# A post-layernorm transformer block on eight cores: one input piece moved within the load order, one copy moved within ScalarE's order

### What does this kernel compute?

```python
qkv = jnp.einsum('bsd,fd->bsf', x, W) + b
q, k, v = jnp.split(qkv, 3, axis=-1)
attn = jnp.einsum('bik,bjk->bij', q, k) / k.shape[-1]
attn = jax.nn.softmax(attn, axis=1)
x = _layernorm(x + jnp.einsum('bij,bjk->bik', attn, v))
h = jnp.einsum('bsd,fd->bsf', x, _ternary(W1)) + b1     # 256 -> 1024
h = jax.nn.gelu(h, approximate=False)
x = _layernorm(x + jnp.einsum('bsf,df->bsd', h, _ternary(W2)) + b2)
```

### What does the change do?

Two moves in program order; no work is added or taken away. On SyncE's queue the first piece of x^T (256 KB) is issued second, between the two halves of `wqk` (257 KB each), and the second half third. In ScalarE's list the copy of the first transposed half, `t_high(0)`, stands ahead of the normalisation of the fifth tile, `normalise(4)`.

```diff
-            for f in range(DC):
-                sp.dma_start(wqk[:, f, :], w_qk[f, :, :]).then_inc(wqk_loaded[f], 16)
+            sp.dma_start(wqk[:, 0, :], w_qk[0, :, :]).then_inc(wqk_loaded[0], 16)
             load_piece(0)
+            sp.dma_start(wqk[:, 1, :], w_qk[1, :, :]).then_inc(wqk_loaded[1], 16)
             load_piece(1)
             sp.dma_start(wv_raw[:], w_v).then_inc(wv_loaded, 16)
             load_piece(2)
...
             load_gelu()
             for k in range(3):
                 normalise(k)
+            t_high(0)
             normalise(4)
-            t_high(0)
             normalise(5)
             gelus([0])
```

### What does the profiler show before the change?

How to read it: one execution, slowest core, us unless ns; L and a number is a source line. 1 busy time by engine, 2 the same in 40 slices (tenths; PEclk the granted TensorE clock), 3 DMA queues, 4 the chain that set the end, 5 groups by cost and what they waited for, 6 DMA issues and landing times.

```text
span 102.4 us, 1618 instructions; the slowest of 8 cores (101.5 to 102.4 us)
## 1 busy us (share of the span) xinstructions
PE 96.0 (94%) x551; PEld 84.1 (82%) x551; DVE 78.1 (76%) x168; ACT 61.0 (60%) x103; POOL 32.9 (32%) x66
## 2 busy tenths in 40 slices
PE   5995999999999999999999999999999999999940
PEld 5885998788888888888888888788888989899930
DVE  1045495889999999998939986979988778694771
ACT  5024849899994999779400424448898456852021
POOL 0000000010522533355801835872292151405250
PEclk9999999999999999999999999999999999999997
DMA  2979999900000000000000000000000001100222
GB/s 64 186 206 343 308 298 354 305 18 0 0 3 0 0 0 3 6 0 0 0 0 0 0 0 6 3 0 0 0 0 0 0 6 50 53 3 1 102 102 102
DMA packets 2456, 6.46 MB, mean 63 GB/s; under 512 B 272, under 2 KB 784, under 8 KB 2192
## 3 DMA queue, kind: packets, MB, share of 16 engines
q1 hardware_dynamic: 2448, 6.36, 20.1%
HBM read 5.31 MB, written 1.05 MB: 62 GB/s over the span
## 4 chain that ended last, share of the span: by engine, by line
PE 73%; DMA 7%; DVE 6%; POOL 5%; issue 3%; ACT 2%; SPq 1%; POOLq 1%; DVEq 0%; ACTq 0%
PE psum L221 59%; DMA p_f<-in_x_t 7%; PE psum L380 7%; POOL rstd L905 3%; PE psum L379 3%; DVE stats L754 2%; DVE x L746 1%; DVE x1t_lo L788 1%; DVE x L736 1%; POOL shift L909 1%; PE psum L376 1%; POOL neg_mean L903 1%; PE psum L402 1%; SPq L195 1%; PE psum L293 1%
## 5 line engine op out<-in xcount | busy, mean ns | idle before, releaser
L380 PE MATMUL psum<-v_hl,p_hi 128*128 128x512 f32 x56 | 20.0, 395 | 0.0
L539 ACT ACTIVATE x<-x,shift,rstd 128x256 f32<-128x256 f32 x11 | 6.6, 602 | 22.1 <-POOL shift L909 22.1
L379 PE MATMUL psum<-v_hl,p_lo 128*128 128x256 f32 x56 | 15.7, 280 | 0.0
L891 POOL TENSOR_TENSOR v_scaled<-v_f,p_rsum 128x256 f32<-128x256 f32 x8 | 5.7, 718 | 26.7 <-DVE p_rsum L723 26.5
L556 ACT ACTIVATE p_f<-psum,column 128x512 f32<-128x512 f32 x16 | 10.8, 689 | 3.8 <-PE psum L221 3.8
L221 PE MATMUL psum<-xt_hi,g_lo 128*128 128x512 f32 x32 | 12.7, 396 | 0.0
L221 PE MATMUL psum<-xt_hi,g_hi 128*128 128x512 f32 x32 | 12.5, 391 | 0.0
L221 PE MATMUL psum<-xt_lo,g_hi 128*128 128x512 f32 x32 | 12.5, 391 | 0.0
L727 DVE TENSOR_TENSOR p_lo<-p_f,p_hi 128x1024 fp32r<-128x1024 f32 x8 | 11.9, 1485 | 0.5 <-ACT p_hi L529 0.5
L380 PEld LDWEIGHTS psum<-v_hl,p_hi 128*128 128x128 f32 x56 | 10.5, 188 | 2.1
L905 POOL TENSOR_TENSOR rstd<-mean_var,neg_half 128x1 f32<-128x1 f32 x16 | 9.8, 614 | 3.8 <-DVE mean_var L758 3.7
(11 more groups left out here) (106 smaller groups left out, 224.3 us busy)
## 6 DMA issues: line engine op xcount, KB each, us to landing
tern_raw<-in_w_t SPq DMA_DIRECT2D x2, 1024.0 KB, 12.0
x<-in_x SPq DMA_DIRECT2D x2, 512.0 KB, 14.3
out<-x SPq DMA_DIRECT2D x3, 256.0 KB, 2.4
wqk<-in_w_qk SPq DMA_DIRECT2D x2, 257.0 KB, 3.1
p_f<-in_x_t SPq DMA_DIRECT2D x2, 256.0 KB, 6.3
p_f<-in_x_t SPq DMA_DIRECT2D x1, 512.0 KB, 8.0
wv_raw<-in_w_v SPq DMA_DIRECT2D x1, 256.0 KB, 7.4
out<-x SPq DMA_DIRECT2D x2, 128.0 KB, 1.9
```

Of the source, the lines that this page charges most:

```text
L379: nc.tensor.matmul(*low, start=False, stop=False)
L380: last = nc.tensor.matmul(*high, start=False, stop=j == TILES - 1)
L539: nc.scalar.activation(x1[:, i, :], x1[:, i, :], ACT.Identity, bias=shift[:, k:k + 1], scale=rstd[:, k:k + 1]).then_inc(normed_act, 1)
```

### How fast was the old version?

| what | value |
|---|---|
| time, median of 2 runs | 104.86 us (103.78 to 105.94) |
| the profiled execution: its own time | 104.18 us |
| the profiled execution: span of the slowest core (core 5) | 102.4 us |
| spans of the other cores | 101.5 to 102.3 us |
| busy share: TensorE, VectorE, ScalarE, GpSimd | 94%, 76%, 60%, 32% |
| chain that ended last: TensorE, DMA, VectorE, GpSimd, ScalarE | 73%, 7%, 6%, 5%, 2% |

### Faster or slower?

New time over old: 1.036, so slower.

The changed kernel takes 108.44 us (107.5 to 109.13, 11 runs) against 104.62 us (103.78 to 108.11, 10 runs): 1.036 times the kernel before, 95% interval 1.030 to 1.042. It is slower, by about 3.8 us. I had forecast 104.7 us, no change.

The account below looks back on a forecast made before the run. TensorE was taken to bound the kernel; about +0.5 us at the start and -0.3 in the middle gave +0.2 us on runs near 104.5, so 104.7 us, range 103.5 to 106.0, with 0.91 for within 2%.

Parts of the forecast that it names:

- what bounds the kernel: Whole kernel: TensorE, busy 94% of the span, bounds it, so what moves the first G products moves the end.
- the operand's second half lands where x's piece did: At the start: M's second half lands near 7.0 us, where x's first piece did; x is unusable on TensorE until M stands.
- lateness alone is absorbed by later waits: After the start: first G product 1.0 to 1.4 us later, much falling into a wait, about 0.2 to 0.8 us left.
- The wait I counted on: TensorE's 1.01 us idle ahead of x's second piece at 10.00, claimed to absorb much of the first G product's delay.
- half of the eight passes that took 2.87 us, about 1.4 us: At the start: M's passes left after its second half lands; with 0.7 us more, first G product near 8.7 to 9.1 us.
- The strongest way to slower: At the start: operand as late as x's piece on slower cores, nothing absorbed, 1.4 us plus a further wait; 106.8 us, slower 0.07.
- The term in the middle: `t_high` no longer waits for the fifth tile's shift; low part starts at most 0.81 us earlier, gain 0.2 to 0.4 us.

### Why was the prediction wrong?

**The main cause.** The kernel became 3.6% (3.8 us) slower because TensorE, which had to wait for the late second half of M's operand, did its next work at half pace on most cores. With the changed load order kept and only that idle time filled by six dummy products, the kernel took 104.69 us, 1.007 of the kernel before, against 1.036: so the pace is worth about 3 us. With the load order alone the ratio was 1.045 (1.032 to 1.058), with ScalarE's order alone 0.991 (0.986 to 0.996), so nothing of the loss comes from ScalarE. As an estimate from these ratios: the load order costs 4.7 us, some 3.0 by pace and 1.6 by lateness (with what the dummies cost), and the move on ScalarE gives 0.9 back.

**Right: what bounds the kernel.** I said that TensorE bounds it and what moves the first G products moves the end. VectorE's first row maximum of the scores, which are worked out from G, started at 17.63 us before and 21.09 us after on core 0. From there to the end of the span the core took 102.3 - 17.63 = 84.7 us before and 105.4 - 21.09 = 84.3 us after. On the slowest core of the changed kernel (core 7) that maximum came 5.8 us later than before (23.04 against 17.23 us), and its span was 5.3 us longer. The whole loss lies ahead of that maximum.

**Right: the operand's second half lands where x's piece did.** I said near 7.0 us; its first reader started at 6.64 to 8.45 us on the eight cores, 7.4 us in the mean, against 5.05 before; x's first piece had its first reader at 7.0 us in the mean before. And nothing could be done with x before M stood.

**Partly right: lateness alone is absorbed by later waits.** I said that 0.2 to 0.8 us would be left of 1.0 to 1.4. The kernel before with six dummies between M's halves had its first G product 1.1 us later in the mean over the cores, and cost 0.5% of 104.4, some 0.5 us. With the changed load order and the gap filled, the first G product came 1.3 us later in the mean and the first row maximum 0.8 us. The time was 0.7 us above that of the kernel before, with the copy's gain of 0.35 us (by its rows) to 0.9 us (by its ratio) inside it. So the load order at full pace costs an estimated 1.1 to 1.6 us, more than I said. The wait I counted on, 1.01 us ahead of x's second piece, was core 5's; before the change core 7 had 0.45 us there, and on the other six the matmuls had none that the trace shows.

**Wrong: the step "half of the eight passes that took 2.87 us, about 1.4 us", with all after it at the pace of before.** On core 5, whose rows I used, the second half of M's operand came near when I said: its passes started at 7.51 us, where I had it land near 7.0. But they took 2.09 us and not 1.4, and from M's end (7.51 + 2.09 = 9.60) to the first G product went 11.38 - 9.60 = 1.78 us, where I had put 0.7. At full pace the four passes took 1.04 to 1.14 us, and that second stretch, which holds the small bias products, 0.87 us (core 1, with the gap filled). So the first G product came at 11.38 us, and I had expected it at 8.7 to 9.1; on the eight cores it came at 8.92 to 12.27.

I had laid durations from a TensorE without a break behind a wait of about 2 us. In the changed kernel its pace behind the wait was another, in two forms. On five of the cores the granted clock fell to 0.50: on core 0 after 1.98 us of idle time, and it stayed there for most of 7 us. From 7 to 15 us that core lost 2 x (0.30 + 0.50 + 0.50 + 0.41) = 3.4 us of full-clock time. On core 7 M's passes took 2.09 us for four on both sides of the idle 2.29 us, and the first four G passes 1.20 us where they had taken 0.72; it had not reached full pace before the wait, and kept half pace until about 16 us. Two cores ran G at 0.71 and 0.72 us and ended at 102.0 and 102.8 us: core 3, idle for 0.94 us, and core 4, which waited 0.90 us ahead of M and hardly at all between its halves. What decides whether a core is hit stays open: with the load order alone a core idle for 1.70 us kept its full pace and one idle for 0.37 us did not.

**Why it had to hit the time.** The metric is the slowest of eight cores. One core that loses its pace is enough, and here six of the eight ran their first G passes at 1.20 us and not 0.72.

**The strongest way to slower was named too small.** I put it at 106.8 us, with the operand late and nothing absorbing it; 108.44 was measured. It counted lateness only. On the slowest core the pace added to it: on core 7 M ended at 10.48 us instead of 6.9, and G's low part began at 17.95 instead of 12.16, so a delay of 3.6 us had grown to 5.8.

**The term in the middle.** I said 0.2 to 0.4 us gained from the copy on ScalarE. The stretch from the transposes to the first feed-forward product shrank from 4.37 to 4.02 us on core 5, and the kernel with that move alone was 0.4 to 1.4 us faster by its interval. The mechanism was as said, the size in the time somewhat larger.

**What could have been read beforehand.** The rows of before hold the two paces already: M's eight passes took 2.18 us on one core and 3.30 on another. (The warm-up's 12 passes took 2.93 us on every core; with the gap filled, twelve like them between M's halves took as little as 1.50.) A sum whose terms come from a TensorE at full pace needed the question whether the change opens a gap ahead of them. The Trainium skill's page "TensorE: Matmul & The Clock Gate", in its Part 1, says that the slow clock of 1.2 GHz is the default and that activity releases the 2.4 GHz. The trace agrees: 0.50 was granted after the idle time, and the same passes took 0.71 us with the gap filled and 1.20 without.

### What carries over to other kernels?

Before an input is moved back in a load queue, ask whether TensorE will stand idle for it in the first microseconds: there the price isn't the wait alone but the pace of the work behind it, here about 3 us, against an estimated 1.1 to 1.6 us for the lateness. If such a wait can't be avoided, a few dummy products in it are cheap (six cost 0.5%, 0.1 to 0.9%, in the kernel before, where they were of no use). A load that its consumer can't use until another has landed belongs behind that other one.

### What did the runs show of the hardware?

**The pace of TensorE isn't always visible in the granted clock.** On core 7 of the changed kernel it is shown as 1.00 from 7 to 17 us, while four G passes took 1.20 us instead of 0.72; with the load order alone, core 0 shows the same:

```profile
9.00:11.00 2.00, 2.00 (x10) 1.81 (x9) 1.07 (x5) 0.75 (x2) 0.00 (x0) 1.00 1.02 322
11.00:13.00 2.00, 2.00 (x10) 2.00 (x11) 2.00 (x7) 1.62 (x3) 0.00 (x0) 1.00 1.06 336
```

It is 10 matmuls in 2 us at a granted 1.00, where core 0 of the kernel before did 18 and 20. That core's span was 107.5 us, the longest of that run. In the first 17 us of these two traces a granted clock below 1.00 came only on cores that had reached the full pace earlier; a core that had not reached it showed 1.00 and ran slowly all the same. The mean duration of a known pass is the safer reading.

**The clock can fall after TensorE has begun to work again.** On core 6 of the changed kernel TensorE was idle for 1.40 us, then did M's second four passes at full pace (1.14 us, from 6.96 us). The granted clock was 0.85 from 8 to 9 us and 0.50 from 9 to 12, and the first four G passes took 1.20 us.
